# Stage two's grouped vector steps split into single instructions, with the four engines' orders drawn up anew

**Profile.** The page is one execution under the profiler, slowest core; times in us unless marked ns, Lnnn a source line. Parts: engine busy times, 40 slices in busy tenths (PEclk is TensorE's granted clock), DMA queues, the critical chain, the costliest instruction groups (busy, mean ns, idle before and its releaser), DMA issues. The chain is left out here.

```text
span 520.1 us, 6805 instructions; the slowest of 8 cores (515.8 to 520.1 us)
## 1 busy us (share of the span) xinstructions
PE 372.1 (72%) x2023; PEld 161.9 (31%) x2023; DVE 412.6 (79%) x928; ACT 309.8 (60%) x797; POOL 175.8 (34%) x244
## 2 busy tenths in 40 slices
PE   2237878868799979898978788833784346586765
PEld 1122222311145444443322132122354113264334
DVE  4988899979898829964999998866877799745884
ACT  1107999889839650688989989932244423442242
POOL 7812000102014430343012020033445689713553
PEclk9857999969899988999999998995587755687599
DMA  4264600001710144026202700000200000000001
GB/s 113 85 142 120 160 11 1 2 1 60 147 37 3 57 100 90 3 63 133 51 0 85 152 9 1 2 0 16 46 1 2 0 0 0 1 1 0 0 1 40
DMA packets 16141, 22.60 MB, mean 43 GB/s; under 512 B 3271, under 2 KB 13386, under 8 KB 15242
## 3 DMA queue, kind: packets, MB, share of 16 engines
q1 hardware_dynamic: 16106, 22.19, 18.4%
HBM read 16.74 MB, written 5.24 MB: 42 GB/s over the span
## 5 line engine op out<-in xcount | busy, mean ns | idle before, releaser
L603 ACT ACTIVATE exps<-ring,f_negmax 128x512 f32<-128x512 f32 x256 | 172.8, 773 | 16.0 <-DVE f_negmax L792 14.6
L792 DVE TENSOR_REDUCE f_negmax<-ring 128x1 f32<-128x512 f32 x256 | 156.8, 675 | 17.4 <-PE ring L988 17.2
L988 PE MATMUL ring<-qs,ks 125*128 125x512 bf16 x256 | 84.5, 395 | 30.3 <-ACT exps L603 27.1
L603 ACT ACTIVATION_READ_ACCUMULATOR exps<-ring,f_negmax 128x1 f32 x256 | 74.9, 293 | 0.0
L999 PE MATMUL f_av<-exps,f_vs 128*32 128x512 f32 x512 | 68.6, 633 | 5.7 <-POOL f_vs L524 5.7
L524 POOL TENSOR_TENSOR f_vs<-f_v,f_inv 128x64 f32<-128x64 f32 x32 | 9.4, 294 | 143.4 <-DVE f_inv L799 143.4
L878 DVE TENSOR_REDUCE a_mx<-ring 128x1 f32<-128x384 f32 (+3 forms) x88 | 50.1, 630 | 8.7 <-PE ring L1017 8.5
L988 PEld LDWEIGHTS ring<-qs,ks 125*128 125x128 bf16 x256 | 21.8, 97 | 108.5 <-ACT exps L603 94.5
L1015 PE MATMUL ring<-ks,qs 125*128 125x128 bf16 (+3 forms) x128 | 30.0, 317 | 4.0 <-DMA qs<-scratch_q 2.5
L1630 ACT ACTIVATE s_silu<-s_gate 128x352 f32<-128x352 f32 x16 | 7.4, 462 | 30.8 <-PE s_up L1931 30.8
L1017 PE MATMUL ring<-mask_qk,identb 128*128 128x128 bf16 (+2 forms) x88 | 22.5, 256 | 0.0
(11 more groups left out here) (242 smaller groups left out, 759.7 us busy)
## 6 DMA issues: line engine op xcount, KB each, us to landing
ks<-scratch_k SPq DMA_DIRECT2D x36, 96.0 KB
qs<-scratch_q SPq DMA_DIRECT2D x12, 288.0 KB
ks<-scratch_k SPq DMA_DIRECT2D x18, 192.0 KB
qs<-scratch_q SPq DMA_DIRECT2D x6, 576.0 KB
scratch_q<-parts_q SPq DMA_DIRECT2D x6, 384.0 KB, 3.2
scratch_k<-parts_k SPq DMA_DIRECT2D x18, 128.0 KB
x<-in_L_attn_x SPq DMA_DIRECT2D x2, 256.0 KB, 3.8
out<-x SPq DMA_DIRECT2D x2, 256.0 KB, 2.3
```

Of the source, the lines that this page charges most:

```text
L603: act.activation(pt[q % NBUF][:, j, i * SEQ:(i + 1) * SEQ], bank("f_scores", n, r), ACT.Exp, bias=f_negmax[:, r % 16:r % 16 + 1], accum_ou ...
L792: dve.tensor_reduce(f_negmax[:, r % 16:r % 16 + 1], bank("f_scores", n, r), AX.X, ALU.max, negate=True).then_inc(f_max_done, 1)
L988: pe.matmul(dst, ks[b][0:MROW, h, kb * P:(kb + 1) * P], qs[b][0:MROW, h, :], start=True, stop=True).then_inc(f_sc_pe, 1)
```

**Timings so far.**

| What | Value |
|---|---|
| time before, median of 3 runs | 526.55 us (523.17 to 530.53) |
| the profiled execution's own time | 522.02 us |
| its span, slowest core | 520.1 us (the cores: 515.8 to 520.1) |
| VectorE (DVE) busy | 412.6 us, 79% |
| TensorE (PE) busy | 372.1 us, 72% |
| ScalarE (ACT) busy | 309.8 us, 60% |
| GpSimd (POOL) busy | 175.8 us, 34% |
| mean granted TensorE clock, dies 0 and 1 | 0.858 and 0.862 |
| chain that ended last, looked at in the window 300 to 525 us, by line | issue 15.8%, s_gate on PE 4.1%, s_kv on DVE 3.5%, s_up on PE 3.2% |

**Reference program.**

```python
def fp4_quant_dequant(x):                        # blocks of 16 along the last dim
    xb = x.reshape(shape[:-1] + (shape[-1] // BLOCK, BLOCK))
    scale = jnp.max(jnp.abs(xb), axis=-1, keepdims=True) / 6.0
    scale = jnp.maximum(scale, jnp.float32(1e-12))
    xn = xb / scale
    idx = jnp.searchsorted(_MID, jnp.abs(xn))
    return (_GRID[idx] * jnp.sign(xn) * scale).reshape(shape)

def _L1_ffn_ref(x, w_gate, w_up, w_down):        # fp4_linear quantises both operands
    gate = fp4_linear(x, w_gate)
    y = fp4_linear(x, w_up)
    h = jax.nn.silu(gate) * y                    # 352 wide
    return fp4_linear(h, w_down)

def _L1_attn_ref(q_x, ...):                      # 16 heads of 8
    fq, fk = jax.nn.elu(q) + 1.0, jax.nn.elu(k) + 1.0
    kv = jnp.einsum('bhnd,bhne->bnde', fk, v)    # summed over heads, per position
    qkv = jnp.einsum('bhnd,bnde->bhne', fq, kv)
    qk = jnp.einsum('bhnd,bnd->bhn', fq, fk.sum(axis=1))
    attn = qkv / (qk[..., None] + 1e-06)
    x = q_x + attn @ wo + bo
    return x + gelu(_ln(x) @ fc_w + fc_b) @ proj_w + proj_b

x = x + 0.5 * _L0_ffn_ref(_layernorm(x), ...)
x = x + _L0_attn_ref(_layernorm(x), ...)
x = x + 0.5 * _L0_ffn_ref(_layernorm(x), ...)
x = x + 0.5 * _L1_ffn_ref(_layernorm(x), ...)    # stage two, first FP4 layer
x = x + _L1_attn_ref(_layernorm(x), ...)         # stage two, linear attention
x = x + 0.5 * _L1_ffn_ref(_layernorm(x), ...)    # stage two, second FP4 layer
```

**Change tried.**

`hidden` becomes seven steps of one instruction each (`h`, `h_max`, `h_over`, `h_inv`, `h_exponent`, `h_shift`, `h_round`); `scales_x` and `round_x` take an index, one instruction each; the statistics of x1 become a step of their own. The instructions, their operands and their number stay the same. The four order tables of stage two are new. In stage one the two steps are written with their indices and stand in the same place.

```diff
@@ -146,40 +146,48 @@
 
 
 XB, HB, MCH = NT * D // QB, FF // QB, MLP // P
-Q_LAG = 2
 ROW_LOADS, COL_LOADS = 8, 8
 BIASES = 5
 STAGE2_POOL = """
-    q_scale:1 divide_x:1 divide_h:0.0 scale_x:1 divide_h:0.1-2 scale_h:0.0 divide_h:0.3 scale_h:0.1-2 divide_h:1.0
-    scale_h:0.3 scale_h:1.0 divide_h:1.1-2 l_scale:0.0 scale_h:1.1 divide_h:1.3 scale_h:1.2-3 l_scale:0.1
-    l_scale:1.0 features:0.0-1 l_scale:1.1 features:0.2 mult1:0.1 features:0.3 mult1:0.3 mult2:0.1 mult2:0.3
-    features:1.0-1 den:0 features:1.2 divide:0 mult1:1.1 features:1.3 mult1:1.3 l_scale:0.2 mult2:1.1 mult2:1.3
-    x_plus:0 den:1 divide:1 l_scale:1.2 q_scale:2 divide_x:2 x_plus:1 scale_x:2 q_scale:3 divide_x:3 divide_h:2.0-1
-    scale_x:3 scale_h:2.0 divide_h:2.2-3 scale_h:2.1-2 divide_h:3.0 scale_h:2.3 divide_h:3.1-2 scale_h:3.0-1
-    divide_h:3.3 scale_h:3.2-3
+    q_scale:1 divide_x:1 divide_h:0.0 scale_h:0.0 divide_h:0.1 scale_x:1 divide_h:0.2-3 scale_h:0.1-3 divide_h:1.0-2
+    scale_h:1.0-2 divide_h:1.3 l_scale:0.0 scale_h:1.3 l_scale:0.1 l_scale:1.0-1 features:0.0-3 mult1:0.1 mult1:0.3
+    mult2:0.1 mult2:0.3 features:1.0-3 den:0 mult1:1.1 divide:0 mult1:1.3 mult2:1.1 mult2:1.3 x_plus:0 l_scale:0.2
+    den:1 divide:1 l_scale:1.2 x_plus:1 q_scale:2 divide_x:2 scale_x:2 q_scale:3 divide_x:3 divide_h:2.0-1 scale_x:3
+    scale_h:2.0 divide_h:2.2 scale_h:2.1 divide_h:2.3 scale_h:2.2-3 divide_h:3.0-1 scale_h:3.0 divide_h:3.2
+    scale_h:3.1 divide_h:3.3 scale_h:3.2-3
 """
 STAGE2_ACT = """
-    silu:0.0-2 magic:0.0 silu:0.3 magic:0.1 q_xT:1 magic:0.2 hT:0.0 silu:1.0 hT:0.1 magic:0.3 silu:1.1 hT:0.2
-    silu:1.2 magic:1.0 hT:0.3 silu:1.3 magic:1.1-2 hT:1.0 magic:1.3 hT:1.1-3 z:0 zT:0 project:0.0-3 z:1 zT:1
-    project:1.0-3 attT:0 z2:0 z2T:0 gelu:0.0-1 attT:1 gelu:0.2-3 z2:1 z2T:1 gelu:1.0-3 q_xT:2 silu:2.0-2 magic:2.0
-    silu:2.3 magic:2.1 q_xT:3 magic:2.2 silu:3.0 hT:2.0-1 magic:2.3 silu:3.1-2 magic:3.0 silu:3.3 hT:2.2 magic:3.1
-    hT:2.3 magic:3.2 hT:3.0-1 magic:3.3 hT:3.2-3
+    silu:0.0-1 magic:0.0 silu:0.2-3 q_xT:1 hT:0.0 magic:0.1 silu:1.0 magic:0.2-3 silu:1.1 hT:0.1 silu:1.2 hT:0.2
+    magic:1.0 silu:1.3 magic:1.1 hT:0.3 magic:1.2 hT:1.0-1 magic:1.3 hT:1.2-3 z:0 zT:0 project:0.0-2 z:1 project:0.3
+    zT:1 project:1.0-3 attT:0 z2:0 z2T:0 attT:1 gelu:0.0-3 z2:1 z2T:1 gelu:1.0-3 q_xT:2 silu:2.0-1 magic:2.0 silu:2.2
+    magic:2.1 silu:2.3 hT:2.0 q_xT:3 magic:2.2 hT:2.1 magic:2.3 silu:3.0 hT:2.2 silu:3.1 hT:2.3 magic:3.0 silu:3.2
+    magic:3.1 silu:3.3 hT:3.0 magic:3.2 hT:3.1 magic:3.3 hT:3.2-3
 """
 STAGE2_DVE = """
-    q_stats:1 q_apply:1 scales_x:1 hidden:0.0 round_x:1 hidden:0.1 bias:0 operands:0 hidden:0.2-4 hidden:1.0
-    hidden:0.5 hidden:1.1-2 q_x:0 l_stats:0 hidden:1.3 l_apply:0 hidden:1.4-5 z_stats:0 shift:0.1 q_x:1 l_stats:1
-    l_apply:1 z_stats:1 mult1:0.0 sum1:0.0 mult1:0.2 mult2:0.0 sum1:0.1 shift:1.1 sum2:0.0 sum1:0.2-3 mult2:0.2
-    sum2:0.1-3 mult1:1.0 invert:0 sum1:1.0 mult1:1.2 mult2:1.0 sum1:1.2 x1:0 sum1:1.1 shift:0.2 mult2:1.2 sum1:1.3
-    sum2:1.2 sum2:1.1 sum2:1.0 sum2:1.3 invert:1 x1:1 shift:1.2 l_x:0 q_stats:2 q_apply:2 scales_x:2 round_x:2 l_x:1
-    q_stats:3 hidden:2.0 q_apply:3 scales_x:3 hidden:2.1 round_x:3 hidden:2.2-4 hidden:3.0 hidden:2.5 hidden:3.1-4
-    q_x:2 hidden:3.5 q_x:3
+    q_stats:1 q_apply:1 scales_x:1.0 h:0.0 scales_x:1.1 h_max:0.0 scales_x:1.2 h_over:0.0 operands:0 h_inv:0.0
+    round_x:1.0 h:0.1 h_exponent:0.0 h_max:0.1 round_x:1.1 h_shift:0.0 h_over:0.1 round_x:1.2 h_round:0.0 round_x:1.3
+    h:0.2 h_inv:0.1 h_max:0.2 bias:0 h:0.3 h_over:0.2 h_max:0.3 h_exponent:0.1 h_over:0.3 h_inv:0.2-3 h_shift:0.1
+    h_exponent:0.2 h_round:0.1 h:1.0 h_exponent:0.3 h_shift:0.2 h_max:1.0 h_shift:0.3 h:1.1 h_round:0.2-3 h_over:1.0
+    h_max:1.1 h_inv:1.0 h_over:1.1 h:1.2 h_inv:1.1 h_max:1.2 h_exponent:1.0-1 h_over:1.2 h_inv:1.2 h_shift:1.0 h:1.3
+    h_shift:1.1 h_exponent:1.2 h_round:1.0-1 h_shift:1.2 h_max:1.3 h_round:1.2 h_over:1.3 q_x:0 h_inv:1.3 l_stats:0
+    h_exponent:1.3 h_shift:1.3 l_apply:0 h_round:1.3 z_stats:0 shift:0.1 q_x:1 l_stats:1 l_apply:1 z_stats:1 shift:1.1
+    mult1:0.0 sum1:0.0 mult1:0.2 sum1:0.1-2 mult2:0.0 sum1:0.3 sum2:0.0 mult2:0.2 sum2:0.1-3 mult1:1.0 sum1:1.0
+    mult1:1.2 invert:0 sum1:1.2 mult2:1.0 sum1:1.1 sum2:1.0 mult2:1.2 sum1:1.3 x1:0 sum2:1.2 x1_stats:0 sum2:1.1
+    sum2:1.3 shift:0.2 invert:1 x1:1 x1_stats:1 shift:1.2 l_x:0 q_stats:2 q_apply:2 scales_x:2.0-2 round_x:2.0-3 l_x:1
+    q_stats:3 q_apply:3 scales_x:3.0-2 h:2.0 h_max:2.0 h_over:2.0 round_x:3.0 h_inv:2.0 round_x:3.1 h:2.1
+    h_exponent:2.0 h_max:2.1 round_x:3.2 h_shift:2.0 h_over:2.1 h_round:2.0 h_inv:2.1 round_x:3.3 h:2.2 h_exponent:2.1
+    h_max:2.2 h_over:2.2 h_shift:2.1 h_inv:2.2 h_round:2.1 h:2.3 h_exponent:2.2 h_max:2.3 h_over:2.3 h_inv:2.3
+    h_shift:2.2 h_round:2.2 h_exponent:2.3 h_shift:2.3 h:3.0 h_round:2.3 h_max:3.0 h_over:3.0 h_inv:3.0 h:3.1
+    h_max:3.1 h_exponent:3.0 h_over:3.1 h_inv:3.1 h_shift:3.0 h:3.2 h_exponent:3.1 h_max:3.2 h_round:3.0 h_shift:3.1
+    h_over:3.2 h:3.3 h_inv:3.2 h_max:3.3 h_round:3.1 h_exponent:3.2 h_over:3.3 h_shift:3.2 h_inv:3.3 h_round:3.2 q_x:2
+    h_exponent:3.3 h_shift:3.3 h_round:3.3 q_x:3
 """
 STAGE2_PE = """
-    gateup:0.0-2 q_xT:1 gateup:0.3 hT:0.0 gateup:1.0 down:0.0 hT:0.1-2 gateup:1.1-2 hT:0.3 down:0.1-3 gateup:1.3
-    hT:1.0-1 down:1.0 hT:1.2 down:1.1 hT:1.3 down:1.2-3 zT:0 qkv:0.0-3 zT:1 qkv:1.0-3 attT:0 wo:0 z2T:0 fc:0.0-3
-    attT:1 wo:1 proj:0.0-3 z2T:1 fc:1.0-2 proj:1.0 fc:1.3 proj:1.1-3 q_xT:2 gateup:2.0-3 q_xT:3 hT:2.0 gateup:3.0
-    hT:2.1 gateup:3.1 down:2.0 hT:2.2 gateup:3.2-3 down:2.1 hT:2.3 hT:3.0 down:2.2-3 hT:3.1 down:3.0 hT:3.2 down:3.1
-    hT:3.3 down:3.2-3
+    gateup:0.0-3 q_xT:1 hT:0.0 gateup:1.0 down:0.0 gateup:1.1 hT:0.1 down:0.1 gateup:1.2 hT:0.2 down:0.2 gateup:1.3
+    hT:0.3 down:0.3 hT:1.0-1 down:1.0 hT:1.2 down:1.1-2 hT:1.3 down:1.3 zT:0 qkv:0.0-3 zT:1 qkv:1.0-3 attT:0 wo:0
+    z2T:0 attT:1 fc:0.0-1 wo:1 proj:0.0 fc:0.2-3 proj:0.1-3 z2T:1 fc:1.0-3 proj:1.0-3 q_xT:2 gateup:2.0-3 hT:2.0
+    q_xT:3 down:2.0 hT:2.1 gateup:3.0 down:2.1 hT:2.2 gateup:3.1 down:2.2 hT:2.3 gateup:3.2 down:2.3 gateup:3.3
+    hT:3.0-1 down:3.0 hT:3.2 down:3.1 hT:3.3 down:3.2-3
 """
 
 
...
@@ -1337,18 +1345,21 @@
                           qx["rstd"][:, t:t + 1], ALU.subtract, ALU.mult).then_inc(qx["xn_done"], 1)
 
 
-def x_scales(dve, qx, n):
-
-    dve.wait_ge(qx["xn_done"], NT * (n + 1))
-    if n >= 1:
-        dve.wait_ge(qx["scale_done"], n)
-    dve.tensor_reduce(qx["amax"][:, :, 0], x_blocks(qx["xn"]), AX.X, ALU.max,
-                      apply_absolute_value=True).then_inc(qx["amax_done"], 1)
-    dve.wait_ge(qx["amax_done"], n + 1)
-    dve.tensor_scalar(qx["over"][:, :, :], qx["amax"][:, :, :], TIE_DOWN / FP4_MAX, TIE_DOWN * SCALE_MIN,
-                      ALU.mult, ALU.max).then_inc(qx["over_done"], 1)
-    dve.wait_ge(qx["over_done"], n + 1)
-    dve.reciprocal(qx["inv"][:, :, :], qx["over"][:, :, :]).then_inc(qx["inv_done"], 1)
+def x_scales(dve, qx, n, i):
+
+    if i == 0:
+        dve.wait_ge(qx["xn_done"], NT * (n + 1))
+        if n >= 1:
+            dve.wait_ge(qx["scale_done"], n)
+        dve.tensor_reduce(qx["amax"][:, :, 0], x_blocks(qx["xn"]), AX.X, ALU.max,
+                          apply_absolute_value=True).then_inc(qx["amax_done"], 1)
+    if i == 1:
+        dve.wait_ge(qx["amax_done"], n + 1)
+        dve.tensor_scalar(qx["over"][:, :, :], qx["amax"][:, :, :], TIE_DOWN / FP4_MAX, TIE_DOWN * SCALE_MIN,
+                          ALU.mult, ALU.max).then_inc(qx["over_done"], 1)
+    if i == 2:
+        dve.wait_ge(qx["over_done"], n + 1)
+        dve.reciprocal(qx["inv"][:, :, :], qx["over"][:, :, :]).then_inc(qx["inv_done"], 1)
...
-            def hidden_and_rounded(n, t, tr):
-
-                j, jr = NT * n + t, NT * n + tr
-                hidden, rounded = t < NT, tr >= 0
-                if rounded:
-                    dve.wait_ge(h_divided, jr + 1)
-                    dve.tensor_scalar(hm[tr][:, :].bitcast(U32), hy[tr][:, :].bitcast(U32), EXPONENT, None,
-                                      ALU.bitwise_and).then_inc(h_exponent, 1)
-                if hidden:
-                    dve.wait_ge(silu_done, j + 1)
-                    if n >= 1:
-                        dve.wait_ge(h_divided, j + 1 - NT)
-                    dve.tensor_tensor(h[t][:, :], silu[t % 2][:, :], ps_up[:, 0:FF], ALU.mult).then_inc(h_done, 1)
-                    dve.wait_ge(h_done, j + 1)
-                    if n >= 1:
-                        dve.wait_ge(h_scale_done, j + 1 - NT)
-                    dve.tensor_reduce(h_amax[t][:, :, 0], blocks(h[t]), AX.X, ALU.max,
-                                      apply_absolute_value=True).then_inc(h_amax_done, 1)
-                if rounded:
-                    dve.wait_ge(h_magic, jr + 1)
-                    dve.scalar_tensor_tensor(out=hy[tr][:, :], in0=hm[tr][:, :], scalar=MAGIC, in1=hy[tr][:, :],
```

(101 more changed lines are left out.)

**Effect.** New time over old: 1.0067, so slower.

With the change the kernel takes 527.36 us (median of 20 runs, 524.0 to 532.6); beside it the kernel before takes 523.28 us (20 runs). The ratio is 1.0067, 95% interval 1.0047 to 1.0087: slower by 0.7%, a small loss and a sure one. Medians are of all runs, ratios only of those in which no die ran at a lowered clock, so the two can differ a little. The forecast was 519 us.

The account below looks back on a forecast made before the run. The last 163 us were taken as bound by a chain hopping between engines, held up by DVE's fixed order, with no engine saturated. Gains of 2 + 3 + 2.5 = 7.5 us led from 526.55 to 519 us, range 511 to 526.

Parts of the forecast that it names:

- The second FP4 layer: Stage two's second FP4 layer: about 2 us gained by filling DVE's gap, 1.5 us from waits on the path.
- the 3.94 us gap before the first product: DVE in the second FP4 layer: normalising sequence 3 and its scales move into this idle time, about 2 us gained.
- The waits for ScalarE's magic: Both FP4 layers: 0.66 us waits, some 4 us per layer; splitting lets other work fill 1.5 us in each.
- The first FP4 layer: Stage two's first FP4 layer: split steps let other work fill waits, 1.5 us gained on the path.
- The attention: Stage two's attention: features before POOL's products let DVE's product go first; half counted for DVE's waits, 2.5 us gained.
- The way to the other side: Last three stretches: later POOL products, queued DVE sums and finer steps' waits lose some 2 us each, about 532 us.

**Why the prediction was wrong.**

The forecast was 519 us (511 to 526), by 7.5 us of gain; the kernel took 527.36 us and lost 3.5 us by its ratio of 1.0067 (1.0047 to 1.0087). The forecast started from 526.55 us, a median of three runs; the median of 20 is 523.28, so from the better base the same gain would have meant 515.8 us, and the miss is larger than it looks.

**The main cause.** The attention's new orders cost 10.4 us: the stretch from the first FP4 layer's last update to the attention's first grew from 61.3 to 71.7 us (mean of eight cores), while the FP4 layers became 3.3 and 3.4 us shorter. With the attention's part of the four tables alone put back, and everything else of the change kept, the kernel took 517.74 us, ratio 0.988 to before (0.984 to 0.992), and the stretch 61.3 us. Between VectorE's first broadcast product and the second x1 (x1 is a sequence's x with the attention's output added) the orders alone cost 8.8 us: 48.5 us before, 57.3 after, 48.6 with them put back. The rest of the 10.4 us lies at the start and is treated at the end of this section.

**The second FP4 layer: right in its sum.** The forecast put 2 us on filling the 3.94 us gap before the first product and 1.5 us on waits filled by split steps. The layer took 50.0 us in place of 53.4. The first product no longer waits, though the second now waits 1.70 us (core 3); from sequence 1's attention update to the third product it is 12.8 us where it was 15.1 (mean of eight cores), 2.3 us gained. The waits for ScalarE's magic were over-counted: on the core that was read, four of the eight tiles had one of 0.66 us, 2.6 us in each FP4 layer and not some 4; 1.6 us of them are left in this layer on core 3. And 0.9 us of the 3.4 were gained ahead of sequence 1's attention update, in a part that the forecast did not count.

**The first FP4 layer: right in direction, too small.** 1.5 us were forecast, 3.3 came (44.7 to 41.5 us). But the first broadcast product came only 1.8 us earlier, as the attention's start became 1.5 us longer.

**The attention: wrong, and here the sum failed.** The step was: VectorE's broadcast product that GpSimd's held for 3.75 us will go first, VectorE will then wait for GpSimd's product, count half, 2.5 us gained. That product did go first (1.36 us), and the wait did come (3.67 us), which is already more than the hold it removed. But the step looked at one meeting of the two engines, counted it for two and left the others out. VectorE's eight products went from 16.1 to 20.0 us and its idle time between them from 2.0 to 3.7 us; GpSimd's products lost their lengthening altogether (2.60 to 2.62 us each, where four of eight had taken 3.60 to 3.74). The new orders kept GpSimd free and held VectorE, the busier engine. Two edits to the changed tables show this is causal and how touchy it is. With VectorE's reciprocal and GpSimd's division of sequence 0 each moved ahead of a product, VectorE's products fell to 15.6 us, GpSimd's took the waits, and the kernel went to 523.7 us (ratio 1.0008, where the change had 1.0067). With two sums put ahead of two products in VectorE's table, these products fell from 3.8 to 2.5 us each and the kernel took 523.2 us (1.0001).

The Trainium skill has this rule, in SBUF — State Buffer, section "Who interferes with whom": a VectorE instruction with two SBUF inputs and a GpSimd instruction that reads SBUF contend, the one issued second being blocked until the first has finished, and on trn2 a reduction never takes part. The trace agrees: 3.80 us for a product that starts 0.02 us behind GpSimd's of 2.61 us, and never over 1.36 us for one sum of the same size.

**What the forecast left out: the chain of sequence 0.** It did not follow x1 of sequence 0 through the tables. Before, x1 stood on VectorE 30.9 us behind the first product, ahead of most sums of sequence 1, so that sequence 0's normalisation, its turn and its fc products ran beneath them. Afterwards it stood at 40.2 us, with one more product and three more sums ahead of it, and sequence 0's MLP fell behind the attention of sequence 1, ahead of its output product: the time from VectorE's last sum to the second x1 went from 6.4 to 10.7 us. A part of this, about 1.5 us by an estimate from rows of one core, is TensorE's clock, 0.60 in this stretch where it was 0.99: the turn of att took 1.12 us in place of 0.63, and four fc matmuls 2.90 us where the next four took 1.88. With TensorE's and ScalarE's attention orders alone put back the stretch grew to 13.2 us (ratio 1.0124); with them put back and sequence 0's division and x1 moved forward as well it was 6.9 us. That last kernel, with all features still ahead of the products, was at 1.0002 to before and not at 0.988, so the two parts do not make up the whole; a 3.2 us wait for GpSimd's first product was left in it. How the rest divides was not tried.

**The way to the other side**, by which the change would cost time, was priced at 532 us, with 2 us lost in each of the three stretches (first FP4 layer, attention, second FP4 layer). Its first words named what happened (GpSimd's products later, VectorE's sums in a queue behind a strict order), but it spread the loss evenly, where two stretches gained and the third lost five times that. And where it would strike could have been seen: the attention's window of before was the one in which both engines were fullest, VectorE 47.4 and GpSimd 43.0 of 61 us, where GpSimd had 21.5 of 45 and 24.6 of 57 in the FP4 layers.

**1.5 us at the start of the attention** belong to neither of these two. With all attention orders back the time from the first FP4 layer's last update to the first broadcast product was still 8.4 us, against 7.2 before. The windows of before and then of after, both core 0 (columns: window, length, busy us of PE, PEld, DVE, ACT and POOL, and then the granted clock in parts of full speed):

```profile
385.00:397.00 12.00, 5.25 (x25) 4.28 (x25) 10.28 (x35) 3.63 (x10) 7.83 (x11) 0.72 0.00 0
397.00:410.00 13.00, 7.76 (x34) 3.94 (x33) 7.93 (x31) 8.65 (x24) 5.77 (x6) 0.89 0.00 1
```

```profile
385.00:397.00 12.00, 7.58 (x36) 6.55 (x36) 9.54 (x37) 4.52 (x14) 6.76 (x8) 0.69 0.01 2
397.00:410.00 13.00, 10.25 (x20) 3.83 (x20) 7.88 (x26) 8.77 (x24) 5.85 (x7) 0.50 0.00 0
```

From 397 us on TensorE's granted clock was 0.89 before and 0.50 after, the level of 1.2 GHz; over the start itself it was 1.00 before and 0.54 after, and 0.55 with the attention's orders back (means of eight cores). TensorE's turn of z of sequence 0 and its first q, k, v products, before (core 1) and then after (core 3):

```profile
403.23 0.63 PE L1918 MATMUL s_turn_bank<-ident,s_z 128*128 128x128 f32 x4 [0.91 <-ACT s_z L1653]
404.82 0.88 PE L1968 MATMUL s_pair<-s_wqkv,s_xnT 128*128 128x384 f32 x2 [0.96 <-ACT s_xnT L1669]
```

```profile
401.40 1.09 PE L1955 MATMUL s_turn_bank<-ident,s_z 128*128 128x128 f32 x4 [1.36 <-ACT s_z L1669]
403.44 1.62 PE L2005 MATMUL s_pair<-s_wqkv,s_xnT 128*128 128x384 f32 x2 [0.96 <-ACT s_xnT L1685]
```

The two rows are 1.2 us longer after, most of the 1.5 us. In the window ahead TensorE had been busy for longer than before (7.58 of 12 us, not 5.25). What brought the clock down was not tested.

**What to carry to other kernels.**

When two engines lock each other out, "kept apart" says nothing yet: ask at each meeting which of them waits, and let it be the one with idle time; give the busier one a reduction, or anything that does not take part, to do meanwhile. Follow the earlier of two interleaved sequences through every in-order table to its last product: an instruction moved behind four others delays all that should run beneath them. And splice a redrawn schedule stretch by stretch: here two stretches gained 6.7 us, one lost 10.4, and putting back the tables of two engines at a time gave 3.9 and -0.2 us, where all four gave 10.4.

**What the runs showed of the hardware.**

The exclusion is by operands, not by operation. In the changed kernel the product s_h of silu and up, whose second operand lies in PSUM, took at most 0.52 us on all eight cores, also beside a running POOL instruction of two inputs, while s_hy, of the same size with both operands in SBUF, took up to 1.10 us. VectorE's timeline of core 3:

```profile
387.44 0.51 DVE L1780 TENSOR_TENSOR s_h<-s_silu,s_up 128x352 f32<-128x352 f32 x1
...
389.58 1.10 DVE L1806 SCALAR_TENSOR_TENSOR s_hy<-s_hm,s_hy 128x352 f32<-128x352 f32 x1
```

and POOL's:

```profile
387.23 0.93 POOL L1556 TENSOR_TENSOR s_hy<-s_h,s_h_inv 128x352 f32<-128x352 f32 x1 [0.35 <-DVE s_h_inv L1797]
389.36 1.97 POOL L1565 TENSOR_TENSOR s_hq<-s_hy,s_h_scale 128x352 f32<-128x352 f32 x2 [1.20 <-DVE s_hy L1811]
```

The same page of the Trainium skill, SBUF — State Buffer ("Who interferes with whom"), says that a VectorE instruction with at most one SBUF input does not contend outside the two-port modes; these rows agree.

A small instruction can hide a long wait: POOL's denominators of sequence 0, 0.44 us before, took 1.38 us in the changed kernel: it began at 432.07, beside a VectorE product of 1.34 us that began at 431.81, and ended 0.3 us behind it. The page Perfetto Trace Analysis of the Trainium skill, section "GPSIMD Engine Instruction", advises timing a GpSimd instruction by the spacing of starts and not by its span. Here both agree: two products from 413.97 to the next at 419.12 make 2.58 us each, and a single span reads 2.61.
